# A transformer layer on eight cores: the query and key bias moved from TensorE to VectorE, 16-bit column numbers, and new instruction lists

## The diff under test

Four things change. (1) The bias of q and k is no longer turned into three bf16 rows (unit `bias`) and added by a matmul. A copy of it, scaled by 64, is kept in column form, and VectorE adds it as the scalar of one `scalar_tensor_tensor` per half quad, which multiplies (x + bias) by the sine and the cosine table together. (2) The column numbers that `onehot` compares are first cast to fp16 by ScalarE (unit `iota`). (3) The fills at the head of VectorE's program become units, `fill` and `ids`, in its list. (4) All five lists are laid anew; ScalarE and VectorE may now split weights and round rows in different orders, which their semaphore counts now allow (`split_hi_at`, `abs_at`, `job_in`). GpSimd's rope sums keep their number and size and read from the new layout.

```diff
 ORDERS = {            # the first units of each list; all five differ further on
     "pe": units("""
-        0.bias 0.xT.1 0.qk.0 0.qk.1 0.count.d 0.count.u 0.qk.2 0.qk.3 0.qk.4 0.qk.5 0.qk.6 0.qk.7 0.v.0 0.qk.8 0.v.1 0.qk.9
-        1.xT.1 0.ctxT 1.qk.0 0.M.a.0.0 1.qk.1 0.M.a.1.0 1.v.0 0.M.a.0.1 1.qk.2 0.sink 1.v.1 0.M.a.0.2 0.turn_rows.0
+        0.xT.1 0.qk.0 0.qk.1 0.count.u 0.qk.2 0.count.d 0.qk.3 0.qk.4 0.qk.5 0.qk.6 0.v.0 0.qk.7 0.qk.8
+        0.qk.9 0.v.1 1.xT.1 1.v.1 1.qk.0 1.qk.1 0.sink 0.M.a.0.1 1.qk.2 0.M.a.1.0 0.ctxT 0.M.a.0.0 1.qk.4
...
     "dve": units("""
-        0.ln.1 0.bias 0.nrm.1 0.wsplit.1 0.wsplit.0 0.xT.1 0.onehot 0.wsplit.3 0.wsplit.10 0.qk.0 0.wsplit.2 0.qk.1
-        0.count.d 0.count.u 0.wsplit.11 0.qk.2 0.wsplit.4 0.qk.3 0.split.1 0.wsplit.5 0.wsplit.6 0.split.2 0.qk.4
+        0.fill 0.ids 0.ln.1 0.nrm.1 0.wsplit.1 0.wsplit.0 0.xT.1 0.onehot 0.qk.0 0.wsplit.2 0.qk.1 0.qk.2 0.split.1
+        0.wsplit.3 0.wsplit.11 0.wsplit.6 0.wsplit.4 0.wsplit.5 0.qk.3 0.count.d 0.qk.4 0.split.2 0.split.3
...
-        cosT = sb("cosT", [P, N], F32)
-        sinT = sb("sinT", [P, N], F32)
+        sincos = sb("sincosT", [P, 2, N], F32)
+        cosT = sincos[:, 1, :]
         bqk = sb("bqk", [P, QP], F32)
-        bq3 = sb("bqk_thrice", [P, BR], F32)
-        bT = sb("bqk_rows", [BR, P], BF16)
-        pick = sb("pick", [BR, QP], BF16)
+        bqs = sb("bqk_scaled", [P, QP], F32)
...
-        ab = ROT[:, 0:4 * N].rearrange("p (i k n) -> p i k n", i=2, k=2)
-        abcos = ROT[:, 4 * N:8 * N].rearrange("p (i k n) -> p i k n", i=2, k=2)
+        rot = ROT[:].rearrange("p (i s k n) -> p i s k n", i=2, s=2, k=2)
...
-        iota = wf[0]
+        iota, iota16 = wf[0], FB[:, 0:F // 2].bitcast(F16)
...
                 elif what == "qk":            # TensorE
                     wait(pe, claim(at, *unit), drained(at, "xT", 1))
                     if g == 0:
-                        wait(pe, drained(at, "bias"))
                         pe.wait_ge(lo_done, split_at[unit[1]] + 1)
                     for h in range(2):
                         u, col, out = QUAD_ORDER[unit[1]], h * P, ps[:, 0, h * N:(h + 1) * N]
-                        pe.matmul(out, bT[:], pick[:, 2 * u + h:2 * u + h + 1].broadcast_to([BR, N]), start=True, stop=False)
                         for c in range(CD):
                             ins = product(out, lambda k: wqk[k][:, u, c, col:col + P], lambda k: xT[1][k][:, c, :],
-                                          HL, False, c == CD - 1)
+                                          HL, c == 0, c == CD - 1)
                     ins.then_inc(done, 1)
...
+                elif what == "iota":          # ScalarE
+
+                    act.wait_ge(idx_ld, 16 * len(indices))
+                    act.activation(iota16, iota, ACT.Copy).then_inc(iota_rdy, 1)
...
                     wait(pool, drained(at, *unit))          # GpSimd, qk
-                    wait_at(pool, rope_rot, g, QUADS, n + 1)
                     wait_at(pool, rope_lo[n % 2], g, QUADS // 2, n // 2)
-                    pool.tensor_tensor(rsum[:, k, 0, :], abcos[:, k, 0, :], ab[:, k, 1, :], ALU.subtract)
-                    pool.tensor_tensor(rsum[:, k, 1, :], abcos[:, k, 1, :], ab[:, k, 0, :], ALU.add).then_inc(rope_sum, 1)
+                    pool.tensor_tensor(rsum[:, k, 0, :], rot[:, k, 1, 0, :], rot[:, k, 0, 1, :], ALU.subtract)
+                    pool.tensor_tensor(rsum[:, k, 1, :], rot[:, k, 1, 1, :], rot[:, k, 0, 0, :], ALU.add).then_inc(rope_sum, 1)
...
-            fill(dve.memset(bq3[:], 0.0))          # VectorE, ahead of its list
-            fill(dve.memset(pick[:], 0.0))
-            dve.wait_ge(fills, n_fill[0])
-            dve.wait_ge(id_ld, 2 * 16)
-            for r in (0, 32, 64):
-                fill(dve.tensor_copy(pick[r:r + QP, :], id32[r:r + QP, r:r + QP]))
-                fill(dve.tensor_scalar(bq3[:, r:r + QP], bqk[:], WS, None, ALU.mult))
-            fill(dve.tensor_copy(id16[:], id32[:]))
...
-                elif what == "bias":
-
-                    wait(dve, filled(at, *unit))
-                    step(dve.tensor_copy(bT[:], ps[0:BR, 0, 0:P]))
-                    settled(g)
-                    step(dve.tensor_tensor(SUM[0:BR, 0:P], ps[0:BR, 0, 0:P], bT[:], ALU.subtract))
-                    settled(g)
-                    step(dve.tensor_copy(bT[32:32 + QP, :], SUM[32:32 + QP, 0:P]))
-                    step(dve.tensor_copy(bT[64:64 + QP, :], SUM[64:64 + QP, 0:P]))
-                    settled(g)
-                    dve.tensor_tensor(bT[64:64 + QP, :], SUM[64:64 + QP, 0:P], bT[64:64 + QP, :],
-                                      ALU.subtract).then_inc(free_sem(at, *unit), 1)
...
+                elif what == "ids":
+
+                    dve.wait_ge(id_ld, 2 * 16)
+                    dve.tensor_copy(id16[:], id32[:]).then_inc(bias_rdy, 1)
+                    dve.tensor_scalar(bqs[:], bqk[:], WS, None, ALU.mult).then_inc(bias_rdy, 1)
...
                     for c in range(FC + CD):      # VectorE, onehot
                         k = FL if c == FC - 1 else P
                         out, w = (onehot_d[c], F) if c < FC else (onehot_u[c - FC], D)
-                        ins = dve.tensor_scalar(out[0:k, 0:w], iota[0:k, 0:w], idxf[0:k, c:c + 1], None, ALU.is_equal)
+                        ins = dve.tensor_scalar(out[0:k, 0:w], iota16[0:k, 0:w], idxf[0:k, c:c + 1], None, ALU.is_equal)
...
                     wait_at(dve, rope_sum, g, QUADS, n - 1)      # VectorE, qk
-                    x = ps[:, 0, 0:2 * N].rearrange("p (k n) -> p k n", k=2)
-                    dve.tensor_tensor(abcos[:, k], x, cosT[:].unsqueeze(1).broadcast_to([P, 2, N]), ALU.mult).then_inc(rope_rot, 1)
-                    dve.tensor_tensor(ab[:, k], x, sinT[:].unsqueeze(1).broadcast_to([P, 2, N]),
-                                      ALU.mult).then_inc(free_sem(at, *unit), 1)
+                    if g == 0 and n == 0:
+                        dve.wait_ge(bias_rdy, 2)
+                    for h in range(2):
+                        col = 2 * QUAD_ORDER[n] + h
+                        ins = dve.scalar_tensor_tensor(out=rot[:, k, :, h, :], in0=ps[:, 0, h * N:(h + 1) * N].unsqueeze(1).broadcast_to([P, 2, N]),
+                                                       scalar=bqs[:, col:col + 1], in1=sincos[:], op0=ALU.add, op1=ALU.mult)
+                    ins.then_inc(free_sem(at, *unit), 1)
```

More of the change, by code:

```diff
@@ new lines @@
+        0.later.0 0.qload.0 0.split.8 0.qload.2 0.split.9 0.wload.16 0.qload.3 0.later.1 1.split.0 0.wload.17
+        0.sink 1.split.1 0.mT.a.0.0 1.cload 0.wload.12 1.split.2 0.wload.22 0.wload.19 0.wload.14 0.wload.15
+        1.split.3 0.mT.a.1.0 1.qload.0 0.wload.21 1.split.4 0.wload.18 0.wload.20 1.split.5 1.kload 1.split.6
+        1.split.7 1.qload.1 1.qload.2 1.split.8 1.split.9 1.qload.3 0.xkload 1.mT.a.0.0 0.mT.c.0.0 0.mask_rows.6
+        0.mask_rows.7 1.mT.a.1.0 0.mT.c.1.0 1.xkload 1.mT.c.0.0 1.mT.c.1.0 0.D.0 0.D.1 1.D.0 1.D.1
@@ new lines @@
+        0.S.a.0.0 0.S.a.0.1 0.turn_rows.1 0.V.a.0.0 0.mT.a.1.0 0.S.a.0.2 1.qk.7 0.V.a.0.1 0.OT.a.0.0 0.S.a.0.3
+        0.V.a.0.2 0.turn_rows.2 0.S.a.1.0 0.OT.a.0.2 0.OT.a.0.1 0.V.a.0.3 0.S.a.1.1 0.V.a.1.0 1.qk.9 0.S.a.1.2
+        0.OT.a.0.3 0.V.a.1.1 1.qk.8 0.S.a.1.3 0.turn_rows.3 0.V.a.1.2 0.Y.a.0.0 0.OT.a.1.0 0.Y.a.0.1 0.Y.a.0.2
+        0.Y.a.0.3 1.M.a.0.0 0.OT.a.1.1 0.V.a.1.3 0.xk 1.M.a.1.0 0.OT.a.1.2 1.M.a.0.1 0.OT.a.1.3 1.M.a.1.1
+        0.Y.a.1.0 0.Y.a.1.1 0.Y.a.1.2 0.Y.a.1.3 0.xT.2.0 1.M.a.0.2 0.turn_rows.4 1.M.a.0.3 0.xq.0 0.xv.1
@@ new lines @@
+        1.M.a.1.2 1.mT.a.0.0 0.xT.2.1 1.M.a.1.3 0.xv.0 1.ctxT 0.M.c.0.1 0.M.c.0.0 0.xq.1 1.mT.a.1.0 1.S.a.0.0
+        1.S.a.0.1 0.M.c.1.1 0.mT.c.0.0 1.V.a.0.0 1.xk 1.V.a.0.1 1.S.a.0.3 0.M.c.1.0 1.OT.a.0.1 0.S.c.0.0
+        1.S.a.0.2 0.turn_rows.5 0.V.c.0.0 1.V.a.0.3 1.OT.a.0.0 0.S.c.0.1 0.mT.c.1.0 1.V.a.0.2 1.S.a.1.0
+        0.V.c.0.1 1.OT.a.0.3 0.S.c.1.0 0.turn_rows.6 1.OT.a.0.2 1.S.a.1.1 0.OT.c.0.0 1.V.a.1.0 1.S.a.1.2
+        1.Y.a.0.0 1.Y.a.0.1 1.Y.a.0.2 1.Y.a.0.3 0.V.c.1.0 0.Y.c.0.0 0.S.c.1.1 1.xT.2.0 1.OT.a.1.0 1.V.a.1.2
@@ new lines @@
+        1.xq.0 0.turn_rows.7 1.V.a.1.1 0.V.c.1.1 1.OT.a.1.2 1.OT.a.1.1 1.S.a.1.3 0.OT.c.1.0 1.M.c.0.0 1.M.c.0.1
+        0.qT.0 1.V.a.1.3 0.Y.c.1.0 0.U.0 0.G.0 1.mT.c.0.0 1.Y.a.1.0 1.OT.a.1.3 1.Y.a.1.1 1.Y.a.1.2 1.Y.a.1.3
+        1.S.c.0.0 1.xv.0 1.xT.2.1 1.V.c.0.0 1.xq.1 1.S.c.0.1 1.xv.1 1.M.c.1.0 1.M.c.1.1 1.V.c.0.1 0.qT.1
+        1.mT.c.1.0 1.OT.c.0.0 0.tT.0 0.G.1 1.Y.c.0.0 0.U.1 1.S.c.1.0 1.V.c.1.0 1.S.c.1.1 1.V.c.1.1 1.OT.c.1.0
+        0.D.0 1.Y.c.1.0 1.qT.0 0.tT.1 1.G.0 1.U.0 0.D.1 1.tT.0 1.qT.1 1.G.1 1.U.1 1.D.0 1.tT.1 1.D.1
@@ L103 @@
[L103 to L107, removed]
+        0.iota 0.wsplit.1 0.wsplit.0 0.xT.1 0.wsplit.2 0.wsplit.6 0.wsplit.11 0.split.0 0.split.1 0.wsplit.3
@@ new lines @@
+        0.wsplit.10 0.wsplit.4 0.wsplit.5 0.wsplit.7 0.split.2 0.split.3 0.count.d 0.count.u 0.wsplit.9
```

(61 more changed lines are left out.)

96 lines of the change are left out of this document (27 added, 69 removed).

## The program it belongs to

```python
def reference(x, ctx_512, ...):          # x (32, 100, 256), ctx (32, 1444, 64)
    x = x + attention(_layernorm(x), ...)      # 32 heads, 8 key/value heads, head size 64, causal, sinks
    x = x + cross_attention(_layernorm(x), ctx_512, ...)   # 16 heads of 16
    x = x + ffn(_layernorm(x), ...)            # fp8-rounded weights and rows, 256 -> 704 -> 256
    return x

def _apply_rope(x, cos, sin):
    x1, x2 = jnp.split(x, 2, axis=-1)
    return jnp.concatenate([x1 * cos - x2 * sin, x2 * cos + x1 * sin], axis=-1)

# attention
qkv = x @ qkv_w.T + qkv_b
q = qkv[..., :N_HEADS * HEAD_DIM].reshape(Bv, Tv, N_KV, Q_MULT, HEAD_DIM)
k = qkv[..., N_HEADS * HEAD_DIM:(N_HEADS + N_KV) * HEAD_DIM].reshape(Bv, Tv, N_KV, HEAD_DIM)
q = _apply_rope(q, cos[:, None, None, :], sin[:, None, None, :])
k = _apply_rope(k, cos[:, None, :], sin[:, None, :])

# feed-forward: which columns an index list names decides a mask and a count
xr = (x / scale)[:, idx]
```

## The kernel as it stood

| | |
|---|---|
| time of the kernel | 233.04 us (233.00 to 233.13, 3 runs) |
| profiled execution, slowest core | span 231.6 us (cores 228.8 to 231.6) |
| TensorE matmul busy | 180.0 us (78%) |
| VectorE busy | 189.1 us (82%) |
| ScalarE busy | 99.5 us (43%) |
| GpSimd busy | 108.7 us (47%) |
| the chain that ended last | PE 38%, DVE 21%, POOL 20%, issue 12%, DMA 4% |
| bias matmuls (L726) | 40, mean 271 ns, 10.8 us busy in all |
| cosine and sine products (L1318, L1319) | 20 each, mean 563 and 560 ns |

### One profiled run, no edit

One profiled execution on the slowest core, in us unless ns is written; L12 is line 12 of the kernel. 1 busy time (PEld: TensorE's weight loads), 2 busy tenths in 40 slices (PEclk: granted clock), 3 DMA queues, 4 the chain that ended last, 5 costly groups with the idle time before them and its releaser, 6 DMA issues.

```text
span 231.6 us, 4787 instructions; the slowest of 8 cores (228.8 to 231.6 us)
## 1 busy us (share of the span) xinstructions
PE 180.0 (78%) x1734; PEld 154.6 (67%) x1734; DVE 189.1 (82%) x410; ACT 99.5 (43%) x194; POOL 108.7 (47%) x124
## 2 busy tenths in 40 slices
PE   0287475776799798998998999999999897642642
PEld 0175363565688797988986998998989776531321
DVE  4899999999899978999987867555598788777591
ACT  2242532465645575727814445245322444522121
POOL 3106668759878799989342070420022223333000
PEclk9999887999999999999999999999999999995555
DMA  6885383886823167348442000000100000000001
GB/s 145 238 235 163 116 188 131 180 209 170 236 89 102 28 183 181 93 107 198 94 103 65 4 2 4 1 3 6 34 0 4 0 4 1 1 21 18 0 0 35
DMA packets 24169, 19.64 MB, mean 85 GB/s; under 512 B 16422, under 2 KB 20366, under 8 KB 24146
## 3 DMA queue, kind: packets, MB, share of 16 engines
q1 hardware_dynamic: 23602, 17.89, 30.0%
q0 software_dynamic: 544, 1.44, 2.6%
HBM read 14.30 MB, written 4.51 MB: 81 GB/s over the span
## 4 chain that ended last, share of the span: by engine, by line
PE 38%; DVE 21%; POOL 20%; issue 12%; DMA 4%; ACT 2%; SPq 1%; POOLq 0%; DVEq 0%; ACTq 0%
PE slot L632 10%; PE slot L555 8%; POOL ffn_rows L989 4%; POOL split L391 4%; POOL ffn_rows L1023 3%; PE slot L613 3%; POOL ffn_rows L1036 3%; POOL rope_sums L1067 3%; PE slot L801 3%; DVE wqk_lo L1202 2%; POOL rope_sums L1068 2%; PE slot L603 2%; PE slot L579 2%; PE slot L817 2%; DVE rope L1318 2%
## 5 line engine op out<-in xcount | busy, mean ns | idle before, releaser
L632 PE MATMUL slot<-V,probs 101*100 101x68 f32 x256 | 25.1, 251 | 0.0
L632 PEld LDWEIGHTS slot<-V,probs 101*100 101x100 f32 x256 | 24.2, 168 | 0.4 <-issue 0.2
L1036 POOL TENSOR_TENSOR ffn_rows<-ffn_rows 128x512 f32<-128x512 f32 (+2 forms) x8 | 11.3, 1417 | 24.3 <-DVE ffn_rows L1161 24.3
L555 PE MATMUL slot<-xT_hi,wqk_hi 128*128 128x200 f16 x80 | 21.6, 270 | 0.0
L555 PE MATMUL slot<-xT_lo,wqk_hi 128*128 128x200 f16 x80 | 21.5, 269 | 0.0
L555 PE MATMUL slot<-xT_hi,wqk_lo 128*128 128x200 f16 x80 | 21.4, 268 | 0.0
L925 ACT ACTIVATE split<-rope_sums 128x400 f16<-128x400 f32 x20 | 10.7, 535 | 21.3 <-POOL rope_sums L1068 14.4
L726 PE MATMUL slot<-pick,bqk_rows 84*128 84x200 bf16 x40 | 10.8, 271 | 9.7 <-DVE wqk_lo L1202 4.3
L579 PE MATMUL slot<-maskM,idb 100*100 100x400 bf16 x48 | 16.1, 335 | 2.2 <-issue 1.2
L555 PE MATMUL slot<-wo_hi,attn_outT_hi 128*100 128x256 f16 x64 | 17.4, 273 | 0.0
L555 PE MATMUL slot<-wo_hi,attn_outT_lo 128*100 128x256 f16 x64 | 17.4, 272 | 0.0
(11 more groups left out here) (222 smaller groups left out, 594.0 us busy)
## 6 DMA issues: line engine op xcount, KB each, us to landing
rotated_qk<-split SPq DMA_DIRECT2D x20, 200.0 KB, 2.2
QA<-rotated_qk SPq DMA_DIRECT2D x32, 100.0 KB, 2.7
XK<-in_woT SPq DMA_DIRECT2D x8, 256.0 KB, 3.3
QA<-in_wqkT SPq DMA_DIRECT2D x6, 256.0 KB, 6.5
XK<-in_wqkT SPq DMA_DIRECT2D x4, 256.0 KB, 4.7
KA<-rotated_qk SPq DMA_DIRECT2D x8, 100.0 KB
ffn_rows<-in_w_down SPq DMA_DIRECT2D x2, 352.0 KB, 3.6
XK<-in_wvT SPq DMA_DIRECT2D x2, 256.0 KB, 5.6
```

What stands on the lines that cost most here:

```text
L555: ins = pe.matmul(out, a(x), b(y), start=(first and i == 0), stop=(last and i == len(pairs) - 1))
L632: ins = pe.matmul(tile(at, *t)[0:T, n // 4, (n % 4) * W:(n % 4) * W + W], PR[kind][0:keys, p, n * T:(n + 1) * T], v, start=True, stop=True)
L1036: pool.tensor_tensor(w, w, wf[2][0:rows, 0:m * cols], ALU.subtract).then_inc(row_sub, 1)
```

## Forecast, written ahead of the run

VectorE bounds the kernel until about 60 us, then waits run through GpSimd and, from 118 us, TensorE. VectorE's 3.1 and TensorE's 1.3 us make 4.4 us, less about 0.9 us: 229.5 us, range 226.0 to 233.0 us.

## Timing with the edit

Slower: a run takes 1.6% more time than it did.

| | before | changed |
|---|---|---|
| time of the kernel | 233.02 us (232.76 to 233.13, 4 runs) | 236.45 us (236.17 and 236.74) |
| profiled execution, cores | 228.8 to 231.6 us | 232.3 to 234.9 us |
| VectorE busy | 189.1 us (82%) | 185.4 us (79%) |
| TensorE matmul busy | 180.0 us (78%) | 183.0 us (78%) |

The changed kernel is slower: ratio 1.0162, 95% interval 1.0119 to 1.0204.

What follows compares the result with a forecast made beforehand.

Steps and rivals of the forecast that it cites:

- the order of the lists: All five engine lists: laying them anew was predicted to add or take a microsecond or two either way.
- a gain of 3.5 us: Whole kernel: 4.4 us saved on VectorE and TensorE together, about 0.9 us taken off for weight loads and GpSimd; 229.5 us.
- the rope products: VectorE's rope products: still two passes over 400 elements, 0.56 us each before, so nothing won or lost.
- The gain on the comparisons of column numbers: VectorE's eight comparisons from 12.73 us: 3.58 us, estimated to lose half, 1.8 us, with 16-bit numbers.
- The gain of VectorE's shorter start: Head of VectorE: preparations, bias splitting and comparisons save 3.1 us in sum, and the following quads start earlier by it.
- TensorE's dropped bias matmuls: TensorE loses 40 bias matmuls; the 14 between 60 and 120 us, in a nearly full stretch, are worth about 1.3 us.
- The strongest way to the other side: After 120 us the new order starves TensorE, value products or scores waiting for VectorE several times at 1 us; about 234.5 us.

## Looking back

### Why the prediction was wrong

- **The main cause is the order of the lists, which the prediction gave a microsecond or two.** It took each engine's saved operations as a gain of 3.5 us and let the new order add or take a microsecond or two. What failed is that term. With the same new operations under the old lists the span of the middle one of the eight cores is 228.65 us, under the new lists 233.4 us (two executions each, 229.1 and 228.2 against 233.85 and 233.0): the order alone costs 4.8 us, or 4.4 us with two more executions under the old lists (230.15 and 228.55 us). The middle core of the kernel before took 230.0 us. In the kernel's time, which is that of the slowest core, the four executions under the old lists took 231.5, 234.3, 236.3 and 237.4 us, the last two with a single late core, so it scatters too much to size this; but the new operations under the old lists, with 40 matmuls besides, took 233.2 us in nine executions (232.0 to 234.6), where the changed kernel took 236.2 and 236.7 us.
- **Where the new order first loses is seen: two stalls of TensorE, one after the other.** The new list of VectorE splits the last part of the value weights behind seven quads (at 33.74 us; the kernel before had both parts by 24.4 us), while TensorE's list wants the value sums one quad earlier: TensorE idles 4.53 us, until 34.57 us. Then the second group's normalisation stands ahead of the first group's value sums. It waits for a reciprocal root that GpSimd makes behind a gather of 3.68 us, takes 2.73 us itself, and TensorE idles 4.00 us, until 42.99 us. The clock is 0.58 and 0.66 in the two stretches of 10 us from 30 us on (0.84 and 0.97 before), and the first row maximum of self attention starts at 57.4 us instead of 53.3 (median of the eight cores, as are the starts below). Under the old lists, with the same new operations, neither stall is there and it starts at 52.2 us.
- **What each stall costs in the end isn't shown.** With the normalisation moved two quads back its stall was gone on all eight cores, but the kernel took 236.8 us. Its last self-attention row maximum started at 120.0 us in one execution and, in the same program up to there, at 121.8 us in another (122.3 and 121.3 us in two kernels with the new lists as they are, 119.7 to 120.9 us in three with the new operations under the old lists). With the root put ahead of the gathers the stall fell to 1.8 to 2.6 us and nothing was gained (238.0 us). The wait for the value weights, the longer of the two, was in all of these kernels, and no run took it away alone.
- **Half or more of the order's loss comes later, and isn't settled.** From the last self-attention maximum to the end it took, by the medians of one execution each, 110.8 to 112.4 us in four kernels with the new lists, 108.5 and 109.4 us in two with the new operations under the old ones, and 109.5 us in the kernel before. So some 2 to 3 us are lost behind 121 us. One candidate is TensorE's wait for the cross-attention keys, which took 1.9 to 2.4 us on three cores of the changed kernel and was not there in the new operations under the old lists. Another is the tail. Core 3 starts cross attention's last row maximum 2.8 us late, and behind it the new order has the down projection's six matmuls (1.65 us, at the lower clock) between the turning of the last cross-attention result and its output projection, and VectorE then waits 0.49 us for ScalarE where the old order had other work in between: that result is 2.6 us late, the rows of the output projection 3.7 us, the feed-forward rows 4.2 us. Both are read from the traces and weren't tried alone. Two kernels with the lists cut at 118 us took 242.0 and 240.0 us and broke at the cut, so they don't divide the loss.
- **That the rope products, as two passes before and after, win or lose nothing was wrong by about 0.8 us.** The joint product with a bias takes 626 ns, a plain product 563 ns; a quad takes 1.09 us instead of 0.96 us from start to start, which makes 2.6 us for 20 quads. With two plain products in its place, and the bias left out, the middle core was 0.8 us faster, and the time 236.25 us; the intervals of the ratios to the kernel before overlap (1.0073 to 1.0145, and 1.0119 to 1.0204 for the changed kernel), so this size is rough.
- **The gain on the comparisons of column numbers: right in kind, too large.** The prediction halved 3.58 us to 1.8 us by taking 16-bit numbers; they took 2.35 us, so 1.2 us was won.
- **The gain of VectorE's shorter start is real but doesn't last.** The prediction had all following quads start 3.1 us earlier. Under the old lists the third quad's products start 2.0 and 3.8 us earlier on the two cores read. At the first row maximum 1.1 us is left, at the last one of self attention 0.1 us, at the end 1.1 us. Between 30 and 40 us TensorE's clock was there 0.50 to 0.83 on the eight cores, 0.67 in the middle (0.84 before). Under the new lists the gain is gone already there: ScalarE's list begins with the cast of the column numbers, VectorE waits 1.94 us for ScalarE's first weight part, and the low part of the rows starts at 11.84 us, 0.1 us earlier than in the kernel before.
- **The 1.3 us foretold for TensorE's dropped bias matmuls doesn't show.** With one matmul put back into each half quad under the old lists, 40 in all, the middle core's span was 229.4 us, against 228.65 us in two executions and 229.0 us in four without them; as executions of one kernel lie apart by as much, no size can be given.
- **The strongest way to the other side was nearer, but no stall of its kind was found.** The prediction had named, at 234.5 us, a new order that starves TensorE after 120 us behind value products or scores. The time was 2 us above that. The two largest stalls came at 30 to 43 us, in the making of the first group's queries; a loss behind 121 us is there too, but it isn't shown to be of that kind.
- **The old lists wouldn't have given the 3.5 us either.** Under them the middle core gained 1.0 to 1.4 us, but the time is that of the slowest core: in one execution core 6 fell to the lower clock after a wait of 1.77 us, and cores 4 and 6 (231.7 and 231.9 us) ended 2.6 and 2.8 us behind the middle one. Twelve extra matmuls in another such wait, in the new order with the normalisation moved, kept the clock at 1.00 on all cores and left the slowest core at 235.7 us (235.8 without them).

Why the gather and the normalisation took so long is seen in what ran beside them. GpSimd's gather that began at 33.8 us, beside five VectorE operations with two inputs in SBUF (weight splits and query splits, one after the other until 36.6 us), took 3.68 us, where the next gather took 0.96 us; VectorE's normalisation, beside GpSimd's sums, took 2.73 us, where the first group's took 0.73 us. The Trainium skill, on the page "SBUF — State Buffer", section "Who interferes with whom", says that VectorE and GpSimd share a pair of ports that one of them holds for a whole instruction while the other is blocked. By that rule both are expected to be held up as a whole rather than slowed a little, and the trace agrees: the gather ends at 37.47 us, about its own 0.95 us after VectorE's run of five, so it was held through all of them and not through one.

### What to carry to other kernels

A change that comes with new lists is two changes: run the new operations under the old order before crediting or blaming either. In a new order, look first for what an early unit now stands behind on another engine (here value sums behind a weight split that was moved back, and a normalisation behind a root behind a gather), and take that chain at the durations that the engines show side by side, not alone. Work taken off an engine shifts waits of all cores by different amounts, and where the slowest core sets the time the spread of the cores can take back what the middle one gains. A mark inside one execution is not a measurement: here one program's eight-core median lay 1.8 us apart in two executions, as much as the effect that was looked for.

### What the runs showed of the hardware

- Both GpSimd operations that were tried beside a run of five VectorE operations with two SBUF inputs were held until the run ended (at 36.6 us): a gather took 3.68 us instead of 0.95 us on all eight cores and ended at 37.47 us, and with the reciprocal root in its place the root took 3.29 us instead of 0.74 us, ended at 37.19 us, and the gather took 1.05 us.
- The same wait may cost the clock or not. Two cores of one execution waited 1.77 and 1.73 us at the same instruction; one ran at 1.2 GHz from 78 to 88 us (granted clock 0.50), the other stayed at 2.4 GHz (1.00). Waits of 1.9 and 2.4 us for the cross-attention keys left the clock at 1.00 in the changed kernel, and with waits of 1.9 to 2.3 us it fell to 0.76 to 0.88 (118 to 132 us) on four cores of the kernel with the normalisation moved.
- Repeating a matmul per half quad, 40 in all, didn't bring the clock back from 30 to 40 us (middle one of the eight cores 0.69, 0.67 without them, 0.84 in the kernel before).
- A `scalar_tensor_tensor` of 128x400 from PSUM, with a per-partition scalar and a table in SBUF, took 626 ns; a `tensor_tensor` of the same size 563 to 565 ns. Comparisons of 128 x 704 in 16 bits took 2.35 us for eight (two of them of 256 columns), in 32 bits 3.58 us.
